# Softmax weights as exp(score - maximum - ln total), with the logarithm on ScalarE

**Profile.** How to read it: one execution, slowest core, us unless ns; L and a number is a source line. 1 busy time by engine, 2 the same in 40 slices (tenths; PEclk the granted TensorE clock), 3 DMA queues, 4 the chain that set the end, 5 groups by cost and what they waited for, 6 DMA issues and landing times. The chain is left out here.

```text
span 3873.9 us, 65733 instructions
## 1 busy us (share of the span) xinstructions
PE 2395.1 (62%) x17241; PEld 1854.6 (48%) x17242; DVE 2512.5 (65%) x7680; ACT 1158.1 (30%) x3456; POOL 1614.7 (42%) x1673
## 2 busy tenths in 40 slices
PE   1333332477777643935986566547777778659498
PEld 1333332355655433833436555536666666535345
DVE  8677777666666668744778777757787775521302
ACT  0666664111111103731006555532222220110100
POOL 0677775277777400000007777726677760000000
PEclk9999999688888766967996666666666668779698
DMA  2100000366665302604761111114445438334142
GB/s 82 43 15 15 14 15 12 83 160 155 154 157 155 99 0 86 196 0 168 303 265 54 52 52 52 52 33 146 147 149 165 147 122 216 86 136 180 74 170 102
DMA packets 421237, 417.44 MB, mean 108 GB/s; under 512 B 99568, under 2 KB 387312, under 8 KB 409488
## 3 DMA queue, kind: packets, MB, share of 16 engines
q1 hardware_dynamic: 311072, 267.76, 21.6%
q0 software_dynamic: 53248, 89.99, 8.3%
q10 hardware_dynamic: 56816, 58.40, 4.3%
HBM read 249.99 MB, written 165.97 MB: 107 GB/s over the span
## 5 line engine op out<-in xcount | busy, mean ns | idle before, releaser
L1790 POOL DMA_INDIRECT rel_rows<-relation,rel_idx x416 | 396.7, 953 | 809.3 <-issue 809.3
L899 POOL DMA_INDIRECT score_rows<-left,score_ends x416 | 413.7, 994 | 262.3 <-issue 120.0
L602 POOL DMA_INDIRECT records<-sort_rec,sort_place x416 | 403.3, 969 | 241.8 <-issue 128.4
L2164 POOL DMA_INDIRECT messages<-spread_msg,spread_to x416 | 398.4, 958 | 245.8 <-DVE spread_msg L2096 133.2
L1247 PE MATMUL conv_acc<-conv_dense,kept_cuts 128*128 128x512 bf16 (+1 forms) x1500 | 314.2, 371 | 39.3 <-DMA conv_dense<-dense 39.3
L1807 PE MATMUL rel_acc<-rel_hot,rel_rows 128*128 128x128 f32 x832 | 177.6, 381 | 195.7 <-issue 118.0
L1189 PE MATMUL spread_counts<-spread_both,spread_lo 128*128 128x100 bf16 x1216 | 252.2, 360 | 51.2 <-DVE spread_both L1174 51.2
L1202 ACT CAST spread_stage<-spread_counts 128x400 bf16<-128x400 f32 x304 | 149.6, 492 | 434.1 <-PE spread_counts L1189 433.3
L480 PE MATMUL sort_got<-sort_base_hi,sort_oht 128*128 128x25 bf16 x416 | 35.8, 182 | 354.8 <-ACT sort_oht L506 354.8
L929 PE MATMUL score_z<-early_web,score_at_sb 128*128 128x512 f32 x208 | 148.1, 801 | 168.6 <-DMA score_rows<-left,score_ends 114.7
L1807 PEld LDWEIGHTS rel_acc<-rel_hot,rel_rows 128*128 128x128 f32 x832 | 153.2, 276 | 203.6 <-issue 138.4
(11 more groups left out here) (439 smaller groups left out, 6292.7 us busy)
## 6 DMA issues: line engine op xcount, KB each, us to landing
relation<-relation_out SPq DMA_DIRECT2D x50, 1280.0 KB
conv_dense<-dense SPq DMA_DIRECT2D x18, 3200.0 KB
dense<-spread_stage ACTq DMA_DIRECT2D x19, 1600.0 KB
avg_rows<-messages SPq DMA_DIRECT2D x52, 516.0 KB
score_win<-right SPq DMA_DIRECT2D x416, 64.0 KB
leftsrc<-score_rows ACTq DMA_DIRECT2D x52, 512.0 KB, 3.3
gat_rows<-leftsrc SPq DMA_DIRECT2D x52, 512.0 KB
spread_win<-table SPq DMA_DIRECT2D x416, 64.0 KB
```

What stands on the lines that cost most here:

```text
L602: pool.indirect_dma_start(out=d["records"][:, :], out_offset=bass.IndirectOffsetOnAxis(ap=place[:, p, u:u + 1], axis=0), in_=rec[:, p, u, ...
L899: pool.indirect_dma_start(out=rows[:, h, u, :], out_offset=None, in_=d["left"][:, :], in_offset=bass.IndirectOffsetOnAxis(ap=ends[:, h, u: ...
L1790: pool.indirect_dma_start(out=rows[:, h, u, :], out_offset=None, in_=d["relation"][:, :], in_offset=bass.IndirectOffsetOnAxis(ap=idx[:, h, ...
L2164: pool.indirect_dma_start(out=d["messages"][:, :], out_offset=bass.IndirectOffsetOnAxis(ap=to[:, h, u:u + 1], axis=0), in_=msg[:, h, u, :] ...
```

**Timings so far.**

| | us |
|---|---|
| median of 3 runs | 3887.72 |
| lowest and highest | 3880.48 and 3892.22 |
| the profiled execution | 3875.75 |
| its span in the profile | 3873.9 |
| DVE busy | 2512.5 |
| PE busy | 2395.1 |
| ACT busy | 1158.1 |

**Reference program.**

```python
alpha = jnp.einsum('ehc,hc->eh', m, att)
amax = jax.ops.segment_max(alpha, dst, num_segments=n)
expa = jnp.exp(alpha - amax[dst])
denom = jax.ops.segment_sum(expa, dst, num_segments=n)
a = expa / (denom[dst] + 1e-16)
out = jax.ops.segment_sum(x_l[src] * a[:, :, None], dst, num_segments=n)
```

**Change tried.** The first exponential is written to `dst`, so that `val` keeps score - maximum, and the total is summed from `dst`. ACT then takes the logarithm of the totals in seven pieces, DVE subtracts it from `val` in seven pieces, and ACT takes a second exponential in seven pieces. The reciprocal over the whole array and the seven products are gone. Two semaphores order the new steps.

```diff
@@ -1330,7 +1330,7 @@
         turned, out = s.sem("turned"), s.sem("out")
         step = s.sem("step")
         lined, fulled = s.sem("lined"), s.sem("fulled")
-        expd = s.sem("expd")
+        expd, logged, lowered = s.sem("expd"), s.sem("logged"), s.sem("lowered")
         turned2, out2 = s.sem("turned2"), s.sem("out2")
         block = s.block()
         n4 = -(-CT // 4)
@@ -1380,7 +1380,15 @@
             act.wait_ge(step, 17)
             for q in range(n4):
                 a, b = 4 * q, min(CT, 4 * q + 4)
-                act.activation(val[:, a:b, :], val[:, a:b, :], ACT.Exp).then_inc(expd, 1)
+                act.activation(dst[:, a:b, :], val[:, a:b, :], ACT.Exp).then_inc(expd, 1)
+            act.wait_ge(total, 15)
+            for q in range(n4):
+                a, b = 4 * q, min(CT, 4 * q + 4)
+                act.activation(run[:, a:b, :], run[:, a:b, :], ACT.Ln).then_inc(logged, 1)
+            for q in range(n4):
+                a, b = 4 * q, min(CT, 4 * q + 4)
+                act.wait_ge(lowered, q + 1)
+                act.activation(val[:, a:b, :], val[:, a:b, :], ACT.Exp).then_inc(divided, 1)
 
         @block.vector
         def _(v):
@@ -1447,7 +1455,7 @@
             v.tensor_tensor(alike[:, :], edge[:, 2:3], edge[:, 3:4], ALU.not_equal).then_inc(total, 1)
             v.wait_ge(total, 2)
             v.wait_ge(expd, n4)
-            v.tensor_tensor_scan(rf[:, :], kept[:, 0:CL], vf[:, :], 0.0, ALU.mult, ALU.add).then_inc(total, 1)
+            v.tensor_tensor_scan(rf[:, :], kept[:, 0:CL], df[:, :], 0.0, ALU.mult, ALU.add).then_inc(total, 1)
             v.wait_ge(total, 3)
             v.scalar_tensor_tensor(bf[:, :], kept[:, 1:CL + 1], 0.0, rf[:, :], ALU.is_equal, ALU.mult).then_inc(total, 1)
             v.wait_ge(total, 4)
@@ -1481,12 +1489,10 @@
                 v.scalar_tensor_tensor(rf[:, :], away[e], full[:, e:e + 1], rf[:, :], ALU.add, ALU.max).then_inc(total, 1)
             v.wait_ge(total, 14)
             v.tensor_scalar(rf[:, :], rf[:, :], 1e-16, None, ALU.add).then_inc(total, 1)
-            v.wait_ge(total, 15)
-            v.reciprocal(rf[:, :], rf[:, :]).then_inc(total, 1)
-            v.wait_ge(total, 16)
             for q in range(n4):
                 at = slice(4 * q * P, min(CT, 4 * q + 4) * P)
-                v.tensor_tensor(vf[:, at], vf[:, at], rf[:, at], ALU.mult).then_inc(divided, 1)
+                v.wait_ge(logged, q + 1)
+                v.tensor_tensor(vf[:, at], vf[:, at], rf[:, at], ALU.subtract).then_inc(lowered, 1)
             for q in range(n4):
                 v.wait_ge(turned2, q + 1)
                 for j in range(4 * q, min(CT, 4 * q + 4)):
```

**Estimate beforehand.** It took DVE alone to bound the path from totals to weights; logarithms 3.5, load 1.3, exponential 0.6 and transposes about 1.0 us replace the old chain, gaining about 18 us. Forecast 3870 us, range 3861 to 3879 us.

**Effect.** The kernel now needs 0.51% less time.

| | before | with the change |
|---|---|---|
| median, us | 3880.02 (6 runs, 3876.11 to 3892.22) | 3859.84 (6 runs, 3857.58 to 3869.46) |
| profiled execution, us | 3875.75 | 3857.58 |
| span, us | 3873.9 | 3855.8 |
| DVE busy, us | 2512.5 | 2490.5 |
| ACT busy, us | 1158.1 | 1168.9 |

The ratio of the times is 0.9949, 95% interval 0.9935 to 0.9963, so the kernel is 20 us faster, and between 14 and 25 us. The median of before is now that of six runs; the three that were known ahead gave 3887.72 us.

The account below looks back on a forecast made before the run.

Parts of the forecast that it names:

- The gain of 18 us: Softmax phase, totals to weights: copies into alpha begin near 1493.6 us instead of 1512.12 us, gaining 18.5 us, about 18 overall.
- transposes at a lower clock: PE's transposes ahead of the copies into alpha: if they set the pace at a lower clock, half a microsecond is lost.
- The logarithm priced like the exponential: ACT's new logarithms of the totals in the softmax phase: seven pieces cost 3.53 us, as the exponential does.
- One table load hidden, one on the path: ACT, softmax phase: the logarithm's table load is hidden; only the 1.28 us load back to the exponential lies on the path.
- The payback through TensorE's clock: Next phase: less PE idle lowers its clock earlier, paying back 18 us and more, about 3892 us; slower had chance 0.03.
- the base: Whole-kernel time before the change, from which the gain of about 18 us led to 3870 us; runs before spread over 12 us.

**Why the prediction was right on the gain and missed on the time.**

**The cause.** The kernel became 20 us faster (ratio 0.9949, interval 0.9935 to 0.9963) because a reciprocal of 128x3328 elements, 20.95 us long, stood on DVE between the segment totals and the weights while every other engine waited. In the window from 1487 to 1508 us of the kernel before (length, busy of PE, PEld, DVE, ACT and POOL, granted clock, DMA share, GB/s) DVE alone is busy:

```profile
1487.00:1508.00 21.00, 0.00 (x0) 0.00 (x0) 20.97 (x2) 0.00 (x0) 0.00 (x0) 0.50 0.00 0
```

From the totals to the first copy into `alpha` it took 24.98 us before and 6.71 us with the change. The stretch from DVE's first comparison in the softmax phase to the first matmul of the next phase fell from 106.72 to 88.59 us. With the reciprocal alone replaced, by exp(-ln x) on ACT, the stretch was 91.26 us and the kernel took 3857.55 us where the kernel before took 3871.93 us on the same chip. When an unused reciprocal of the same size was put back in the same place of the changed kernel, the stretch was 109.78 us and the kernel took 3876.78 us, against the same 3871.93 us, and the whole gain was gone.

**The gain of 18 us: right.** The sum was 3.5 us of logarithms, 1.3 us of table load, 0.6 us for the first exponential and 1.0 us for four transposes, so copies 6.4 us after the totals and a gain of 18.5 us, of which half a microsecond was set aside for transposes at a lower clock. The trace has 3.53, 1.28, 0.68 (from 1494.02 to 1494.70 us) and 1.15 us, and with three small gaps 6.71 us. The copies took 5.36 us and not 5.23 us. The stretch shrank by 18.13 us.

**The logarithm priced like the exponential: right.** Seven pieces took 3.53 us, the median piece 613 ns for 512 elements per partition. The Trainium skill (ScalarE: Activation LUTs, "What ACT_TABLE_LOAD costs") gives 186 ns + 0.833 ns per element for every function with immediate scale and bias, which is an estimate of 612 ns; the trace agrees.

**One table load hidden, one on the path: right.** The load for the logarithm went at 1457.46 us, ahead of a wait that ended at 1489.17 us. The load back ran from 1492.72 to 1494.00 us, between two passes on ACT with a distance of 1.32 us. With the second exponential replaced by a copy, which needs no load, the stretch was 1.35 us shorter. The Trainium skill (ScalarE: Activation LUTs, "What ACT_TABLE_LOAD costs") counts 1283 ns for a load and about 1380 ns more for a drain, 2.66 us for each switch; here the measurement decides, and the whole switch cost 1.32 us. The Trainium skill (ScalarE: Activation LUTs, "Table sets: the hidden batching unit") says that one set holds both logarithm and exponential, so that the two need one load. This trace does not agree: each of the three passes, exponential, logarithm, exponential, has a load ahead of it, at 1413.39, 1457.46 and 1492.72 us.

**The payback through TensorE's clock: it did not come.** The other side of the prediction was that PE, less idle before the next phase, would see its clock come down earlier in what follows, and the gain be paid back. At the start of the next phase the clock was higher and not lower, and it moved nothing. Windows (length, busy of PE, PEld, DVE, ACT and POOL, granted clock, DMA share, GB/s), first of the kernel before and then of the one with the change:

```profile
1518.10:1521.70 3.60, 3.57 (x8) 1.04 (x8) 0.00 (x0) 3.50 (x10) 0.00 (x0) 0.50 0.63 187
1518.10:1644.00 125.90, 118.72 (x840) 102.62 (x841) 99.21 (x156) 99.26 (x260) 0.00 (x0) 0.97 0.73 217
```

```profile
1502.00:1503.90 1.90, 1.89 (x8) 0.68 (x8) 0.00 (x0) 1.87 (x5) 0.00 (x0) 1.00 0.26 64
1502.00:1627.90 125.90, 117.09 (x841) 102.31 (x842) 99.29 (x156) 99.24 (x260) 0.00 (x0) 0.99 0.74 217
```

With the change the clock did come down, near 1507.7 us, and was back at 1.00 about 3.5 us later; before, it was at 0.50 from the start of the phase until about 1526.4 us. The eight matmuls took 1.89 us instead of 3.57 us, but the next ones wait for DVE, whose first product waited 4.70 us for gathered rows (4.65 us before), and they began 4.85 us after the first of the eight, against 4.81 us before. From the first of these eight to the first of the eight that close the phase of the weighted sums it took 125.89 us with the change and 125.93 us before.

**The step that failed: the base.** The predicted 3870 us was 3887.72 us, the median of the three runs then known, less 18 us, and the range began at 3861 us, 1.2 us above the measured 3859.84 us. Three further runs of the same kernel took 3876.11 to 3879.55 us, less than any of the first three, and all six gave 3880.02 us; 21 later runs, made together with the experiments, gave 3871.93 us. From 3880.02 us the same 18 us lead to 3862 us, 2 us from the measured time. The three runs already spread over 12 us, and the profiled execution stood at 3875.75 us, so the median was in the upper half of what was known. The range took the spread as symmetric about that median. What was mis-sized is the time of before, by 7.7 us of the 10.2 us that the prediction was off; the gain in the softmax phase was not. Why the first three runs were slower than the rest is open.

**What stays open.** The medians differ by 20.2 us and the stretch by 18.1 us. The difference is within the interval of the ratio (14 to 25 us), and the parts of the program outside the stretch, ahead of it and behind it, moved by 2 us and more from one execution to the next, so nothing further is read from it.

**What to carry to other kernels.**

A reciprocal of a large array on DVE is to be priced by its own row: here it took 20.95 us where a subtraction over arrays of the same size took 3.63 us and the seven products 4.04 us, and replacing it alone by exp(-ln x) on an idle ACT shortened the softmax phase by 15.5 us (106.7 to 91.3 us from its first comparison to the next phase). Turning the product into a subtraction ahead of the last exponential then took seven instructions off the path between ACT's exponentials and DVE's copies, worth another 2.7 us; cutting the reciprocal into pieces on the same engine won nothing (107.8 us instead of 106.7 us for the same stretch). Where barriers stand between phases, the gain of one phase can be read to about 0.1 us from two traces: the unchanged part of the softmax phase took 75.73 or 75.74 us in all six. The total needs a base of more than three runs, since the time of the same kernel lay anywhere from 3866 to 3892 us.

**What the runs showed of the hardware.**

- The reciprocal costs DVE 6.3 ns per element of a partition (20.95 us / 3328), 5.8 times the 3.63 us of the subtraction of the maximum over the same 3,328 elements. Cut into seven pieces, the reciprocals took 21.8 us together. The Trainium skill (VectorE: DVE Perf Modes, "First, the fixed hardware budget") says that the reciprocal is an iterative divide repeated eight times; no run here shows its inner steps. The row of that subtraction in the kernel before:

```profile
1448.26 3.63 DVE L1441 TENSOR_TENSOR softmax_val<-softmax_val,softmax_back 128x3328 f32<-128x3328 f32 x1
```

- TensorE's granted clock at the start of the next phase differed from kernel to kernel, though the eight matmuls of 128x512 that open it are the same. Before, they took 3.57 us at a clock of 0.50 (1.2 GHz): the clock had been 1.00 during the last transposes and fell about 1 us after the last of them, while PE was idle. With the change they took 1.89 us at 1.00 (2.4 GHz), after an idle time of 2.9 us, against 3.0 us before.
- What decides that clock is open. How the transposes are spaced does not decide it alone: in one unbroken row they were followed by 1.89 us for the eight with the change and with the reciprocal put back beside the new chain, but by 3.36 us at a mean clock of 0.54 where a copy stood in place of the second exponential.
- ACT's load of a table took 1.28 us and was issued before the wait of the instruction that needed it. The waits of 30 and 39 us here hid it whole; that a wait of 1.3 us would do is an estimate from its length.
